# A GRU with latent attention in its gaps: unit work dealt over two steps, the wide tile at four steps a head

### What does this kernel compute?

```python
def cell(h, x):                                  # scan over 512 time steps
    gi = x @ W_ih + b_ih
    gh = h @ W_hh + b_hh
    i_r, i_z, i_n = jnp.split(gi, 3, axis=-1)
    h_r, h_z, h_n = jnp.split(gh, 3, axis=-1)
    r = jax.nn.sigmoid(i_r + h_r)
    z = jax.nn.sigmoid(i_z + h_z)
    n = jnp.tanh(i_n + r * h_n)
    h_new = (1.0 - z) * n + z * h
...
q = (_rmsnorm(x @ w_q_a, q_a_ln) @ w_q_b).reshape(b, s, H, DQ)        # s = 512, H = 16, DQ = 128 + 64
ckv = x @ w_kv_a
kv = (_rmsnorm(c_kv, kv_a_ln) @ w_kv_b).reshape(b, s, H, DN + DV)
q_pe = _apply_rope(q_pe, cos, sin)
scores = jnp.einsum('bqhd,bkhd->bhqk', qf, kf) * scale                # causal mask follows
p = jax.nn.softmax(scores, axis=-1)
o = jnp.einsum('bhqk,bkhd->bqhd', p, v).reshape(b, s, H * DV)
return o @ w_out
...
x = x + _L0_attn_ref(_L0_cond_ref(cond_2048, x, ...), ...)
x = x + _L0_ffn_ref(_L0_cond2_ref(x, 1, ...), W_up, W_gate, W_down)   # 512 -> 2048 -> 512, ternary weights
```

### What was edited?

The wide tile's units start four steps apart instead of three, one step later after its latents. A narrow tile's latents begin when the tile before has started its last unit and its pace is over, if that is later than the end of its own states. In narrow tiles the rotation, the query projection and the output sums of a unit's two heads are issued in two steps each; transposes of the probabilities move to the step of the latent scores, and the output copy to the step behind the values. Steps with transposes or a rope projection get no filler matmuls. On ScalarE the absolute sums and some weight copies go behind the state copy. The diff, cut to its core:

```diff
-FIRST_UNIT = {P: 13, HALF_P: 12}
+FIRST_UNIT = {P: 14, HALF_P: 12}
 LATENT = {P: dict(q=(1, 2, 3), kv=(4, 5), keep_q=3, keep_kv=5, squares=(4, 6), keys=7, sums=(7, 7), mean=8, diagonal=9,
                   spread=11, scale=11, parts=12, rows=13),
           HALF_P: dict(q=(1, 1, 2), kv=(2, 3), keep_q=2, keep_kv=3, squares=(3, 4), keys=5, sums=(7, 7), mean=7,
                        diagonal=8, spread=10, scale=10, parts=11, rows=12)}
-PACE = {P: 3, HALF_P: 6}
-PHASES = {P: dict(project_rope=1, project=1, copy_q=1, rotate=2, scores_latent=6, scores_rope=6, row_max=6, exponent=7,
-                  normalise=7, turn_probs=9, copy_probs=9, values=12, copy_o=12, output=14),
-          HALF_P: dict(project_rope=1, project=1, copy_q=1, rotate=1, scores_latent=4, scores_rope=5, row_max=5,
-                       exponent=6, normalise=6, turn_probs=8, copy_probs=8, values=12, copy_o=12, output=15)}
-SPLIT_PHASES = dict(low_q=2, low_probs=9)
+PACE = {P: 4, HALF_P: 6}
+PHASES = {P: dict(project_rope=0, project_first=1, copy_q=1, rotate_first=1, scores_latent=3, scores_rope=3, row_max=3,
+                  exponent=4, normalise=4, turn_probs=9, copy_probs=9, values=11, copy_o=11, output_first=14),
+          HALF_P: dict(project_rope=1, project_first=1, project_last=2, copy_q=2, rotate_first=1, rotate_last=2,
+                       scores_latent=4, scores_rope=5, row_max=5, exponent=6, normalise=6, turn_probs=10,
+                       copy_probs=10, values=12, copy_o=13, output_first=15, output_last=20)}
+SPLIT_PHASES = dict(low_q=2, turn_probs=8, copy_probs=8, low_probs=9, output_last=16)
+OUTPUT_FIRST = {P: C, HALF_P: 5}
 SPLIT = len(TILES) - 2
 SPLIT_UNIT = FIRST[SPLIT]
 SPLIT_KEYS = TILES[SPLIT][0]
 SPLIT_STEP = SPLIT_KEYS + HALF_P - 1
-AT_END = {P: {1: dict(values=11, copy_o=11)}, HALF_P: {2: dict(output=14), 1: dict(values=14, copy_o=14, output=16)}}
+AT_END = {P: {1: dict(turn_probs=7, copy_probs=7, values=9, copy_o=9, output_first=12)},
+          HALF_P: {2: dict(output_first=17, output_last=18),
+                   1: dict(turn_probs=8, copy_probs=8, values=10, copy_o=10, output_first=14, output_last=15)}}
+SPLIT_AT_END = {2: dict(copy_o=12, output_first=14, output_last=15),
+                1: dict(values=14, copy_o=14, output_first=16, output_last=16)}
...
     at = 0
     for g, (q, _) in enumerate(UNITS[:FIRST[-1]]):
         pace = TILES[q][1]
         if g == FIRST[q]:
-            at = max(at, sum(TILES[q]) + FIRST_UNIT[pace])
+            at = max(at, sum(TILES[q]))
+            latents[at] = q
+            at += FIRST_UNIT[pace]
         before_last = q == len(TILES) - 2
-        phases = {**PHASES[pace], **(SPLIT_PHASES if before_last else AT_END[pace].get(FIRST[q + 1] - g, {}))}
+        to_end = FIRST[q + 1] - g
+        phases = {**PHASES[pace], **(SPLIT_PHASES if before_last else {}),
+                  **(SPLIT_AT_END if before_last else AT_END[pace]).get(to_end, {})}
         for name, phase in phases.items():
             parts.setdefault(at + phase, []).append((name, g))
-        if g + 1 in FIRST:
-            parts.setdefault(at + phases["output"], []).append(("add_attention", g))
-            parts.setdefault(at + phases["output"] + 1, []).append(("sum_blocks", g))
+        if to_end == 1:
+            done = max(phases["output_first"], phases.get("output_last", 0))
+            parts.setdefault(at + done, []).append(("add_attention", g))
+            parts.setdefault(at + done + 1, []).append(("sum_blocks", g))
         at += PACE[pace]
     late = {part for step, names in parts.items() if step >= T for part in names}
-    assert late == {(name, FIRST[-1] - 1) for name in ("values", "copy_o", "output", "add_attention", "sum_blocks")}
-    return {step: names for step, names in parts.items() if step < T}
+    assert late == {(name, FIRST[-1] - 1)
+                    for name in ("values", "copy_o", "output_first", "output_last", "add_attention", "sum_blocks")}
+    return {step: names for step, names in parts.items() if step < T}, latents
...
-            def project(g):
+            def project(g, which=None):
 
                 q, heads = UNITS[g]
                 width = TILES[q][1]
-                if g > FIRST[-1]:
-                    pe.wait_ge(q_low, g - 1 - SPLIT_UNIT)
-                elif g > FIRST[q] and q >= SPLIT:
-                    pe.wait_ge(q_low, g - SPLIT_UNIT)
-                elif g > FIRST[q]:
-                    pe.wait_ge(q_copied, g)
+                if which != 1:
+                    if g > FIRST[-1]:
+                        pe.wait_ge(q_low, g - 1 - SPLIT_UNIT)
+                    elif g > FIRST[q] and q >= SPLIT:
+                        pe.wait_ge(q_low, g - SPLIT_UNIT)
+                    elif g > FIRST[q]:
+                        pe.wait_ge(q_copied, g)
                 for i, head in enumerate(heads):
+                    if which not in (None, i):
+                        continue
                     for m in range(QC):
                         for n, (w, part) in enumerate(PRODUCTS):
                             mm = pe.matmul(q_out(g)[:, i * width:i * width + width], wqk[:, head, w, m * P:m * P + P],
                                            q_parts[:, part, m, 0:width], start=(m == 0 and n == 0),
                                            stop=(m == QC - 1 and n == 2))
-                mm.then_inc(proj_mm, 1)
+                if which in (None, len(heads) - 1):
+                    mm.then_inc(proj_mm, 1)
...
-                if 0 < g < FIRST[-1] and (earlier := g - (q == 0)) > 0:
-                    pe.wait_ge(o_done, earlier)
+                if 0 < g < FIRST[-1]:
+                    pe.wait_ge(o_done, g - (g == FIRST[1] - 1))
...
-            def output(g):
+            def output(g, which=None):
 
                 q, heads = UNITS[g]
                 width = TILES[q][1]
-                pe.wait_ge(o_done, g + 1)
-                if g == FIRST[q] and q > 0:
-
-                    pe.wait_ge(x1_done, q)
-                for i, head in enumerate(heads):
-                    for c in range(C):
-                        for n, (w, part) in enumerate(PRODUCTS):
-                            mm = pe.matmul(y_bank[:, c * width:c * width + width], wvo[:, head, w, c * P:c * P + P],
-                                           o_parts[:, g % 2, part, i * width:i * width + width],
-                                           start=(head == 0 and c == 0 and n == 0),
-                                           stop=(head == NH - 1 and c == C - 1 and n == 2), skip_group_check=True)
-                mm.then_inc(y_mm, 1)
+                pieces = [(i, head, c) for i, head in enumerate(heads) for c in range(C)]
+                if which != 1:
+                    pe.wait_ge(o_done, g + 1)
+                    if g == FIRST[q] and q > 0:
+
+                        pe.wait_ge(x1_done, q)
+                if which is not None:
+                    first = OUTPUT_FIRST[width]
+                    pieces = pieces[first:] if which == 1 else pieces[:first]
+                for i, head, c in pieces:
+                    for n, (w, part) in enumerate(PRODUCTS):
+                        mm = pe.matmul(y_bank[:, c * width:c * width + width], wvo[:, head, w, c * P:c * P + P],
+                                       o_parts[:, g % 2, part, i * width:i * width + width],
+                                       start=(head == 0 and c == 0 and n == 0),
+                                       stop=(head == NH - 1 and c == C - 1 and n == 2), skip_group_check=True)
+                if which != 0 or width == P:
+                    mm.then_inc(y_mm, 1)
...
-                if any(name in ("project", "scores_latent", "scores_rope", "values", "output") for name, _ in parts):
+                if any(name in ("project_rope", "project_first", "project_last", "scores_latent", "scores_rope",
+                                "turn_probs", "values", "output_first", "output_last") for name, _ in parts):
...
-                if 0 <= t - ABS_STEP < 2 * NPIECE and (t - ABS_STEP) % 2 == 0:
-                    abs_sums((t - ABS_STEP) // 2)
-                if 0 <= t - LAT_W_STEP < 4 * C and (t - LAT_W_STEP) % 2 == 0:
-                    split_latent_weights((t - LAT_W_STEP) // 2)
-                i, k = divmod(t - MIX_STEP, MIX_PACE)
-                if 0 <= i < 2 * C and k == 0:
-                    act.wait_ge(ld_mix, 16 * (i + 1))
-                    act.activation(mix_w[i // C][:, i % C, 0], mix_in, ACT.Copy, scale=UP).then_inc(mix_high, 1)
...
+            def after_state(t):
+
+                if 0 <= t - ABS_STEP < 2 * NPIECE and (t - ABS_STEP) % 2 == 0:
+                    abs_sums((t - ABS_STEP) // 2)
+                if 0 <= t - LAT_W_STEP < 4 * C and (t - LAT_W_STEP) % 2 == 0:
+                    split_latent_weights((t - LAT_W_STEP) // 2)
+                i, k = divmod(t - MIX_STEP, MIX_PACE)
+                if 0 <= i < 2 * C and k == 0:
```

(52 more changed lines are left out.)

### What did one profiled run look like?

How to read it: one execution, slowest core, us unless ns; L and a number is a source line. 1 busy time by engine, 2 the same in 40 slices (tenths; PEclk the granted TensorE clock), 3 DMA queues, 4 the chain that set the end, 5 groups by cost and what they waited for, 6 DMA issues and landing times. The chain is left out here.

```text
span 1502.3 us, 94763 instructions; the slowest of 8 cores (1496.3 to 1502.3 us)
## 1 busy us (share of the span) xinstructions
PE 1452.8 (97%) x38621; PEld 1110.5 (74%) x38621; DVE 1188.7 (79%) x9175; ACT 892.0 (59%) x5752; POOL 33.6 (2%) x63
## 2 busy tenths in 40 slices
PE   5999999999999999999999999999999999999998
PEld 5777776777788877777777777777777777777777
DVE  3777778888888888888888888888888877887743
ACT  4677777766566555665555655555555565665322
POOL 0010110000000000000000000000000000000000
PEclk9999999999999999999999999999999999999989
DMA  6333334431100001011001010110100000001300
GB/s 183 81 86 95 109 97 126 129 98 34 31 4 4 4 15 36 25 36 36 25 25 36 26 36 26 36 36 25 36 25 25 22 4 4 4 4 41 133 2 15
DMA packets 34326, 68.19 MB, mean 45 GB/s; under 512 B 5216, under 2 KB 17760, under 8 KB 33504
## 3 DMA queue, kind: packets, MB, share of 16 engines
q1 hardware_dynamic: 30048, 49.53, 11.3%
q0 software_dynamic: 3840, 12.59, 2.7%
HBM read 55.29 MB, written 6.82 MB: 41 GB/s over the span
## 5 line engine op out<-in xcount | busy, mean ns | idle before, releaser
L1185 DVE STREAM_TRANSPOSE turn<-bank 128x64 f32<-128x64 f32 x2048 | 409.1, 233 | 157.8 <-PE bank L540 151.4
L549 PEld LDWEIGHTS pair<-h_parts,late 128*128 128x128 f16 x8192 | 433.0, 95 | 118.8 <-issue 91.7
L928 ACT ACTIVATE n_coef<-pre 128x2 f32<-128x2 f32 x1024 | 207.4, 207 | 460.9 <-DVE pre L1191 460.9
L549 PE MATMUL pair<-h_parts,late 128*128 128x2 f16 x8192 | 478.2, 165 | 2.0 <-ACT pair L956 2.0
L552 PE MATMUL pair<-h_parts,late 128*128 128x4 f16 x8192 | 471.7, 165 | 0.0
L552 PEld LDWEIGHTS pair<-h_parts,late 128*128 128x128 f16 x8192 | 438.3, 96 | 0.0
L532 PE MATMUL bank<-late,h_parts 128*2 128x256 f16 x8192 | 317.2, 272 | 16.3 <-DVE h_parts L1206 8.4
L540 PE MATMUL bank<-late,h_parts 128*2 128x256 f16 x8192 | 316.0, 273 | 0.1
L1191 DVE TENSOR_REDUCE pre<-turn 128x2 f32<-128x6 f32 x2048 | 268.5, 131 | 1.5
L532 PEld LDWEIGHTS bank<-late,h_parts 128*2 128x2 f16 x8192 | 128.5, 81 | 162.1 <-DVE h_parts L1206 91.9
L1206 DVE TENSOR_TENSOR_SCAN h_parts<-h_coef,pair 128x16 f16<-128x16 f32 x1024 | 191.4, 187 | 47.2 <-issue 2.2
(11 more groups left out here) (225 smaller groups left out, 1520.6 us busy)
## 6 DMA issues: line engine op xcount, KB each, us to landing
raw<-in_ffn POOLq DMA_DIRECT2D x48, 256.0 KB, 3.2
raw<-in_ffn SPq DMA_DIRECT2D x48, 256.0 KB, 3.3
late<-tern_scratch SPq DMA_DIRECT2D x3, 2048.0 KB, 16.7
fold_in<-in_fold SPq DMA_DIRECT2D x16, 320.0 KB, 3.0
fold_in<-in_fold SPq DMA_DIRECT2D x16, 256.0 KB, 2.8
wqk_mem<-in_w_hh SPq DMA_DIRECT2D x4, 768.0 KB, 12.8
tern_scratch<-abs_out SPq DMA_DIRECT2D x24, 128.0 KB, 1.8
tern_scratch<-tern_piece SPq DMA_DIRECT2D x24, 128.0 KB, 1.8
```

Of the source, the lines that this page charges most:

```text
L549: pe.matmul(terms[:, 1:5:2], w_low[:, c, RZ + m * P:RZ + m * P + P], h_parts[:, c, 6:7].to_broadcast([P, 2]), start=(m % 2 == 0 and c == 0 ...
L928: act.activation(n_coef[:, chunks, 3], pre[:, 0, chunks], ACT.Tanh, scale=0.5 / UP).then_inc((r_and_s, s_rest)[half], 1)
L1185: dve.transpose(turn[:, i, HALF_CHUNKS[half], 1:33], rz_bank[:, i * P + half * HALF_P:i * P + half * HALF_P + HALF_P]).then_inc(turned, 1)
```

### How long did it take before?

| | before |
|---|---|
| time of three runs, median (lowest to highest) | 1512.6 us (1508.56 to 1517.15) |
| span of the profiled execution (slowest core, 8 cores 1496.3 to 1502.3) | 1502.3 us |
| PE busy | 1452.8 us, 97% |
| DVE busy | 1188.7 us, 79% |
| ACT busy | 892.0 us, 59% |
| mean granted TensorE clock of this core | 0.989 |
| state scans of the first kind (L1206), two a step | x1024, 187 ns each |

### What was predicted before the run?

The kernel was taken as bound by 512 recurrence steps, only work exceeding each step's room costing time; 30 us gained less 5, nine tenths expected, about 22 us, gave 1490 us, range 1476 to 1504.

### Did it help?

Slower: a run takes 0.58% more time than it did.

| | before | after |
|---|---|---|
| median time (lowest to highest), 19 runs each on one chip | 1508.84 us (1506.31 to 1522.17) | 1520.29 us (1512.72 to 1544.33) |
| ratio after / before, 95% interval | | 1.0058 [1.0038, 1.0078] |
| span of the profiled execution | 1502.3 us | 1514.8 us (8 cores 1499.9 to 1514.8) |
| granted TensorE clock, mean of the slowest core | 0.989 | 0.970 |
| 512-step loop, first to last state scan, mean of 8 cores | 1347.3 us | 1356.3 us |

The account below looks back on a forecast made before the run.

Parts of the forecast that it names:

- that of the output copy: 40 narrow units inside the recurrence: the output copy's step, 0.26 us over the floor, gets its own step, saving 10 us.
- halving the rotation on VectorE: Narrow units: four rotations take 0.93 us, 0.25 over the VectorE room; halved they fit, saving another 10 us.
- transposes beside the latent scores: Fourth and fifth tile: transposes sharing a step with latent scores cost 0.3 to 0.4 us per 16 units, 5 us.
- The named way to a slower end: All 40 narrow units: crowded transpose steps cost 24 us, VectorE savings vanish: 1520 us; slower by over 0.5% had chance 0.04.
- crowded transpose steps: In the slower case, steps with transposes beside latent scores cost 0.6 us in all 40 narrow units, 24 us.
- both VectorE savings: Narrow units: 10 us from the output copy's own step and 10 us from halved rotations.
- the other 10 us: Rest of the forecast's 30 us gain: most of 8 us in the wide tile and 2 us early on.
- The wide tile: Steps of 2.69 us, 0.17 over the floor; 16 units over 64 steps instead of 48 save most of 8 us.
- The early weight copies: Early in the kernel: absolute sums and weight copies moved behind the state copy on ScalarE may give 2 us.

### Why was the prediction wrong?

**Main cause.** The forecast was a gain of 22 us, and the kernel became 0.6% slower. The change issues the output copy of a unit (VectorE's copy of its output sums) one step later. In the last tile inside the loop, and at the end of each narrow tile, the transposes of the next unit are issued one step behind that copy; before, it was two. On TensorE a step's background parts run ahead of its own matmuls, on VectorE behind the step's own scans. So the transposes' turn on TensorE comes while the step before is still in its scans, and they wait for a copy that comes behind them. There are ten such waits, 11.7 us in sum, each in front of the recurrence's own matmuls: six of some 1.5 us in the last tile, one of 1.76 us at the end of the tile before it, and three of 0.35 us. Six steps of the last tile took 4.09 us on the fastest core; before, five of them took 2.83 us and one 3.20 us. The granted clock fell to half behind the waits. With the copy put back alone, the kernel took 1500.5 us, 0.6% faster than before; with the later copy alone in the old kernel, it took 1520.18 us, 0.64% slower than before. So this one step of the sum turned the gain into a loss, some 18 us. Without it the gain is still only 9 of the 22 us; the terms below say what is known of the rest.

**The step of the prediction that failed** is that of the output copy: "it gets a step of its own: 40 x 0.26 = 10 us". It priced the copy by the room on VectorE, and has no term for a wait on its result. The transposes wait for it. Both use one bank: a narrow unit's output sums stand in the first 128 columns of `turn_bank` (`o_out` in the kernel), and the first of the next unit's transposes writes those same columns. The program orders the two by a semaphore (`o_done` in `turn_probs`), a line that stands in the diff. In 28 of the 40 narrow units the transposes moved away by two steps as well and there is no wait; for the last tile and the last unit of each narrow tile the table of phases keeps them at step 8 of the unit. Other columns for the output sums weren't tried; in the last tile there are none, as its four transposes fill all 512 columns of the bank. The Trainium skill, in "PSUM — Partial Sum Buffer", section "PSUM bank collisions raise a hardware error", says that two engines on one bank and quadrant collide whatever the columns. By that rule other columns of this bank would need the wait as well; no run here shows a collision. The same schedule with the output in a bank of its own wasn't tried: the program has a use for each of its eight bank tensors.

**The four narrow tiles ahead of the last** gained 12.6 us (26.4 to 13.8 us over the 2.52 us of a light step, fastest core of each step); the forecast's terms for these 32 units, 0.26 us for the copy, 0.25 us for halving the rotation on VectorE and 5 us against it for transposes beside the latent scores, give about 11 us. The sum agrees, but partly by luck. The steps in which the copy used to stand gained 8.0 us, where 8.3 us were forecast. Those with the whole rotation gained 10.9 us, where 8 us were forecast, and it can't be told apart from the transposes, which left the same steps. The crowded steps cost 2.0 us and not 5 us: in the fifth tile 2.77 us where the latent scores alone had taken 2.61 us. The steps that now hold the first of a unit's output sums take 2.64 us instead of 2.51 us, 5.1 us in all, and no term of the forecast stands for them. In the last tile the copy's old step had taken 3.03 us, so 0.51 us and not 0.26 us over a light step. All these sums carry some doubt: two of the kernels tried differ by 2.3 us in these four tiles though they run the same parts there.

**The named way to a slower end** ended at 1520 us, and 1520.29 us were measured. That is luck. It rested on crowded transpose steps that cost 0.6 us in all 40 narrow units; they cost at most 0.3 us each in the second to fifth tile, and the loss came from waits that it didn't name. Its own terms (24 us more, both VectorE savings gone, the other 10 us kept) add up to about 1527 us and not to 1520 us.

**The wide tile** was expected to give most of 8 us by its pace of four steps a head, and gave 2.3 us (8.2 to 5.9 us over light steps, fastest cores), and nothing in the mean (8.4 to 8.6 us). With filler matmuls back in 16 of its steps it gave 0.5 us (8.2 to 7.7 us), so most of the 2.3 us comes from the dropped fillers and not from the pace. At four steps a head there are more steps, and they still overfill: those with values and scores take 2.75 or 2.62 us, those with the output sums 2.55 to 2.94 us. This term was mis-sized.

**The early weight copies**, moved on ScalarE behind the state copy, were expected to give 2 us and gave 1.8 us on the fastest cores (6.1 to 4.3 us over light steps in steps 1 to 141), and 0.1 us in the mean (7.4 to 7.3 us).

**The ends of the tiles** were not in the sum. They cost 11.0 us instead of 5.1 us on the fastest cores; 3.0 us of that went with the copy put back. What the other 2.9 us are made of wasn't tested. The tiles now follow each other with fewer spare steps, and in one step the values of the fifth tile's last unit share TensorE with the next tile's latents: it takes 3.33 us with the late copy and 3.34 us with the copy back, where these values took 2.64 us before.

**The clock** was not in the sum. In the profiled executions half clock in the loop grew from 5.5 to 47.4 us a core. What cores lost beyond the fastest of each step grew from 3.9 us (1347.3 less 1343.4) to 18.0 us (1356.3 less 1338.3). The Trainium skill, in "TensorE: Matmul & The Clock Gate", section "Terms", gives the penalty as about the throttled time times the clock's missing share; by that an estimate for the 42 us more is 21 us. Measured are 14 us, and the measurement decides; that part of the stretches falls into room of the steps would explain it, but isn't shown. Only the part in the last tile is shown to come from the waits: its half clock is 15.8 us with them and 0.0 us with the copy put back. With the copy put back, 38.0 us of half clock stay elsewhere, and the loop is 13.7 us shorter than before on the fastest cores but only 3.4 us in the mean. That the wide tile's odd heads, whose step holds a rope projection by name and no matmul, had part in it is shown by the kernel with the fillers put back in such steps (6.8 us to 0.0 us of half clock). What brings the clock down between the narrow tiles stays open.

### What carries over to other kernels?

When a part is moved by a step, list who waits for its result on every engine, and look up in which step each of them is issued in every variant of the table, the exceptional tiles and the ends of tiles too; room on the engine that runs the part says nothing of that. In an in-order engine a background instruction that waits one step too early holds up the critical work queued behind it, so its price is the whole rest of the step, here 1.3 to 1.7 us for a 0.28 us copy. Judge such a loop by the length of each step beside its list of parts, and not by sums of busy time, which changed by 2 us of 1188 here.

### What did the hardware show?

Waits of 1.4 to 1.5 us on a TensorE that the pages of the profile have as busy for 95 to 96% of the time were followed by a granted clock of 1.2 GHz: in the last tile half clock went from 0.0 us to 9.8 us a core (mean of eight) when only these waits were added to the old kernel. Which of the waits a stretch followed differed from core to core, so that the fastest core of each step shows little of them. In five of the six profiled executions the core with the longest loop was also one with the most half clock (64.9 us in the changed kernel). In step 28, three cores of the kernel before and seven of the changed one lost 0.2 to 1.5 us for no wait that the profile names. On two cores of the changed kernel half clock followed it there; on one of them it lasted 20.5 us, and its next five steps took 3.8 us each, where six of the others took 2.52 us.
